# A transformer block on one core: norm rows of the second attention's projections moved to GpSimd, the copies of transposed rows to ScalarE

## What was changed

GpSimd writes the norm rows (`proj_norm`), between the gathers and, for the last three tiles, behind them. ScalarE negates the mean for it, makes the factor (`proj_rstd`) and copies the transposed rows (`proj_copy`). VectorE keeps the combine and the statistics (`end_stats`, which was there before), of which each tile now has a place of its own, and the key and value evictions, at new points of its order (`KV_AT`). Gathers have eight places and norm rows four, where there were four and two. The load of the first attention biases, whose place overlaps the new gather places, waits for the last combine.

```diff
+    yg8 = yg4 + [cf(arA, 16384 + 2048 * i, [1024]) for i in range(4)]
-    YGN = (4, 16)
+    YGN = (8, 16)
...
+    KV_AT = {5: (0, 0), 7: (0, 2), 10: (1, 0), 12: (1, 2)}
...
     def xrow(st, lt):
...
+        if st == 2 and lt % 4 >= 2:
+            return arC.ap()[:, ts(lt % 4 - 2, 1024)]
         return xtok[:, lt, :] if st == 3 else xn_tok[:, lt % 2, :]
...
+    def proj_rstd(a, lt):
+        a.wait_ge(sm["ln_aggr"], 17 + lt)
+        a.activation(endlog[:, lt:lt + 1], lnmv[:, lt, 1:2], AF.Ln,
+                     bias=eps2b[:], scale=1.00001).then_inc(sm["ln_log"], 1)
+        a.activation(endneg[:, lt:lt + 1], lnmv[:, lt, 0:1], AF.Copy,
+                     scale=-1.0)
+        a.wait_ge(sm["ln_log"], 17 + lt)
+        a.activation(endrstd[:, lt:lt + 1], endlog[:, lt:lt + 1], AF.Exp,
+                     scale=-0.5).then_inc(sm["ln_rstd"], 1)
+
+    def proj_norm(v, lt):
+        v.wait_ge(sm["ln_rstd"], 17 + lt)
+        if lt >= 4:
+            v.wait_ge(sm["ln_trans"], 32 + lt - 3)
+        v.tensor_scalar(xrow(2, lt), stream[:, lt, :], endneg[:, lt:lt + 1],
+                        endrstd[:, lt:lt + 1], op0=Alu.add, op1=Alu.mult
                         ).then_inc(sm["ln_norm"], 1)
+
+    def proj_copy(a, lt):
+        base = 2048 + (lt % 2) * 1024
+        a.wait_ge(sm["ln_trans"], 33 + lt)
+        a.activation(xnT[:, :, ts(lt)], psB_bf[:, base:base + 1024].rearrange(
+            "p (a c) -> p a c", a=8), AF.Copy).then_inc(sm["ln_copy"], 1)
 
     def ln_transpose(t, st, lt):
         base = 2048 + (lt % 2) * 1024
         t.wait_ge(sm["ln_norm"], st * 16 + lt + 1)
+        if st == 2 and lt >= 2:
+            t.wait_ge(sm["ln_copy"], 32 + lt - 1)
...
+        e.wait_ge(sm["f_res"], 16)
         e.dma_start(arA.ap()[:, EBASE:EBASE + 8192].rearrange(
...
         for i in range(2 * NLT):
             gather(i)
+            if f == 0 and i >= 7 and i % 2 == 1:
+                proj_norm(e, (i - 7) // 2)
+        if f == 0:
+            for lt in range(NLT - 3, NLT):
+                proj_norm(e, lt)
...
     def scalar_attn_b(e):
-        for lt in range(4):
-            ln_rstd(e, 2, lt)
+        proj_rstd(e, 0)
+        for lt in range(1, 4):
+            proj_rstd(e, lt)
+            proj_copy(e, lt - 1)
+        proj_copy(e, 3)
+        proj_rstd(e, 4)
+        proj_rstd(e, 5)
         e.wait_ge(sm["b_bias_ev"], 1)
         for c in range(4):
             for i in range(1, 9):
                 if c < 3 and i % 2 == 1:
-                    ln_rstd(e, 2, 4 * c + 4 + i // 2)
+                    if 4 * c + 6 + i // 2 < NLT:
+                        proj_rstd(e, 4 * c + 6 + i // 2)
+                    proj_copy(e, 4 * c + 4 + i // 2)
...
-        vector_combine(e, 0, 0)
-        e.wait_ge(sm["f_res"], 1)
-        ln_stats(e, 2, 0)
         for lt in range(NLT):
-            ln_norm(e, 2, lt)
-            if lt + 1 < NLT:
-                vector_combine(e, 0, lt + 1)
-                e.wait_ge(sm["f_res"], lt + 2)
-                ln_stats(e, 2, lt + 1)
-            ln_copy(e, 2, lt)
-            if lt >= 4:
-                vector_bkv(e, lt // 4 - 1, lt % 4)
+            vector_combine(e, 0, lt)
+            e.wait_ge(sm["f_res"], lt + 1)
+            end_stats(e, 2, lt, lt)
+            if lt in KV_AT:
+                vector_bkv(e, *KV_AT[lt])
+        vector_bkv(e, 2, 0)
+        vector_bkv(e, 2, 2)
         vector_bkv(e, 3, 0)
```

More of the change, by code:

```diff
@@ L186, in build_nc @@
     Ra = sbuf("Ra", [128, 2, 64], F32)
-    endlog, endrstd, endshift = (Sa[:, 0, ts(i, 16)] for i in range(3))
+    endlog, endrstd, endneg = (Sa[:, 0, ts(i, 16)] for i in range(3))
     bqk = sbuf("bqk", [128, 9], F32)
@@ L289, in build_nc @@
             + [xnTf.bitcast(F32)[:, ts(i, 1024)] for i in range(8)])
-    YGN = (4, 16)
+    yg8 = yg4 + [cf(arA, 16384 + 2048 * i, [1024]) for i in range(4)]
+    YGN = (8, 16)
     def ygslot(f, i):
-        return (yg4, yg16)[f][i % YGN[f]]
+        return (yg8, yg16)[f][i % YGN[f]]
     w1r = [arC.ap()[:, 0:4096], xnTf[:, 0:4096], xnTf[:, 4096:8192]]
@@ L465, in yg_pair @@
         if f == 0:
-            return sm["d_yg"][lt % 2], (lt // 2 + 1) * 32
-        return sm["d_yg"][lt % 8], ((8 if lt % 8 < 2 else 0)
+            return sm["d_yg"][lt % 4], (lt // 4 + 1) * 32
+        return sm["d_yg"][lt % 8], ((4 if lt % 8 < 4 else 0)
                                     + lt // 8 + 1) * 32
[L471 to L495, removed]
     def xrow(st, lt):
@@ L506, in xrow @@
                 xn_tok[:, q - 14, :])
+        if st == 2 and lt % 4 >= 2:
+            return arC.ap()[:, ts(lt % 4 - 2, 1024)]
         return xtok[:, lt, :] if st == 3 else xn_tok[:, lt % 2, :]
[L509 to L515, removed]
-                        ).then_inc(sm["ln_norm"], 1)
+    def proj_rstd(a, lt):
[13 more added lines that the diff above has]
+                        endrstd[:, lt:lt + 1], op0=Alu.add, op1=Alu.mult
+                        ).then_inc(sm["ln_norm"], 1)
+    def proj_copy(a, lt):
[3 more added lines that the diff above has]
+            "p (a c) -> p a c", a=8), AF.Copy).then_inc(sm["ln_copy"], 1)
     def ln_transpose(t, st, lt):
```

## The program it belongs to

```python
x = x + attn_a(layernorm(x))     # 16 heads, per token mix
x = x + ffn(layernorm(x))        # 8 experts of width 512, top 2, and a shared one
x = x + attn_b(layernorm(x))     # causal, 16 query heads, one key/value head
x = x + ffn(layernorm(x))

# ffn ends with, for each token:
expert_out = gate[0] * y[expert0] + gate[1] * y[expert1]
# attn_b begins with:
xn = layernorm(layernorm(x), ln_g, ln_b)
q = xn @ Wq                      # 1024 -> 1024
k, v = (xn @ Wkv) split in two   # 1024 -> 64 and 64
```

## Baseline

| what | value |
|---|---|
| time, median of 3 runs | 2085.84 us (2080.75 to 2086.53) |
| the profiled execution: time and span | 2093.69 us, 2092.1 us |
| spans of the 8 cores | 2034.3 to 2092.1 us |
| TensorE busy | 1574.5 us, 75% of the span |
| VectorE busy | 1240.6 us, 59% |
| ScalarE busy | 1104.3 us, 53% |
| GpSimd busy | 479.7 us, 23% |
| 1152 to 1178 us | TensorE 18.72 us of 26, VectorE 20.89, ScalarE 5.60, GpSimd 6.54 |
| 1204 to 1231 us | TensorE 20.11 us of 27, VectorE 21.68, ScalarE 7.04, GpSimd 3.78 |

### One profiled run, no edit

The page is one execution under the profiler, slowest core; times in us unless marked ns, Lnnn a source line. Parts: engine busy times, 40 slices in busy tenths (PEclk is TensorE's granted clock), DMA queues, the critical chain, the costliest instruction groups (busy, mean ns, idle before and its releaser), DMA issues.

```text
span 2092.1 us, 35397 instructions; the slowest of 8 cores (2034.3 to 2092.1 us)
## 1 busy us (share of the span) xinstructions
PE 1574.5 (75%) x11659; PEld 744.4 (36%) x11659; DVE 1240.6 (59%) x1797; ACT 1104.3 (53%) x1845; POOL 479.7 (23%) x411
## 2 busy tenths in 40 slices
PE   4775898899888966888882787877777659788820
PEld 1332222222222233255561344444443323555510
DVE  1664688888887665433336847787776653333335
ACT  3664899999999723012121227798995521111200
POOL 1000000000000074146552200000004630445551
PEclk9997888898888976899996999799999869998965
DMA  8012444433446311278976415111210121676779
GB/s 197 20 16 41 75 61 66 61 51 56 56 71 74 36 66 56 67 229 268 296 247 204 147 56 112 52 62 72 82 42 27 71 87 37 223 241 222 242 257 308
DMA packets 83201, 243.32 MB, mean 116 GB/s; under 512 B 25648, under 2 KB 30256, under 8 KB 74834
## 3 DMA queue, kind: packets, MB, share of 16 engines
q0 software_dynamic: 47648, 143.28, 29.4%
q1 hardware_dynamic: 33074, 89.38, 12.4%
q10 hardware_dynamic: 2304, 8.39, 1.0%
HBM read 321.76 MB, written 76.62 MB: 190 GB/s over the span
## 4 chain that ended last, share of the span: by engine, by line
PE 48%; issue 16%; ACT 14%; DVE 8%; DMA 6%; POOL 5%; another core or an unknown queue 1%; ACTq 0%; SPq 0%; DVEq 0%; POOLq 0%
PE psB L934 7%; ACT arC L1471 6%; PE psB L1095 6%; PE psA L1081 5%; ACT arD L1402 4%; PE psA L978 4%; PE psB L1056 3%; PE psA L1159 3%; POOL arA L558 3%; DMA xnT<-w_b,widx 2%; PE psA L1042 2%; PE psA L882 2%; PE psB L949 2%; PE psB L978 2%; DMA xnT<-ys,arC 2%
## 5 line engine op out<-in xcount | busy, mean ns | idle before, releaser
L1471 ACT ACTIVATE arC<-psA 128x1024 bf16<-128x1024 f32 (+1 forms) x320 | 264.8, 906 | 41.3 <-PE psA L1229 23.3
L1435 ACT ACTIVATE arA<-psA,b1all 128x128 bf16<-128x128 f32 x312 | 89.2, 368 | 349.8 <-PE psA L1081 168.2
L1869 DVE COPY arA<-psB 128x1024 f32<-128x1024 f32 x78 | 95.5, 1225 | 245.7 <-PE psB L1095 173.7
L934 PE MATMUL psB<-xnT,arC 128*128 128x512 bf16 x768 | 234.1, 398 | 7.2 <-DVE arA L1664 6.1
L1983 DVE TENSOR_TENSOR arD<-arC,arA 128x1024 bf16<-128x1024 bf16 (+1 forms) x320 | 189.6, 608 | 77.3 <-ACT arC L1471 63.1
L1402 ACT ACTIVATE arD<-psA 128x1024 bf16<-128x1024 f32 x171 | 214.6, 1255 | 31.3 <-PE psA L982 31.2
L558 POOL TENSOR_SCALAR arA<-stream,lnmv,Sa 128x1024 bf16<-128x1024 f32 x24 | 100.3, 4188 | 450.0 <-ACT Sa L552 450.0
L1686 DVE TENSOR_REDUCE Sa<-arC 128x1 f32<-128x1024 f32 x128 | 156.0, 1219 | 67.2 <-ACT arC L1408 65.7
L978 PE MATMUL psA<-arA 64*128 64x512 bf16 x342 | 143.7, 421 | 32.3 <-ACT arD L1402 17.9
L1686 DVE TENSOR_REDUCE Sa<-xn_tok 128x1 f32<-128x1024 f32 x128 | 155.9, 1218 | 15.4 <-ACT xn_tok L1408 10.7
L1229 PE MATMUL psA<-arA,arC 64*128 64x512 bf16 (+3 forms) x640 | 121.8, 372 | 38.8 <-ACT arC L1471 33.6
(11 more groups left out here) (346 smaller groups left out, 3086.4 us busy)
## 6 DMA issues: line engine op xcount, KB each, us to landing
ys<-arA SPq DMA_DIRECT2D x78, 512.0 KB
w_b<-W_t POOLq DMA_DIRECT2D x16, 1024.0 KB, 19.3
stream<-x SPq DMA_DIRECT2D x16, 512.0 KB, 12.8
arA<-tbl SPq DMA_DIRECT2D x8, 1024.0 KB, 5.7
out<-stream ACTq DMA_DIRECT2D x16, 512.0 KB
arC<-w_inT_t POOLq DMA_DIRECT2D x24, 256.0 KB, 3.8
xn<-arA SPq DMA_DIRECT2D x24, 256.0 KB, 2.0
arA<-tbl SPq DMA_DIRECT2D x8, 768.0 KB, 4.1
```

Of the source, the lines that this page charges most:

```text
L934: mm = e.matmul(ps, wring[:, j % 6, kk, :], xnT[:, kk, ts(lsub, 512)], start=(kk == 0), stop=(kk == 7))
L1471: e.activation(ering[:, r % 3, :, a:512], sbank(n)[:, :, a:512], AF.Exp, bias=-CSTAB, scale=0.125).then_inc(sm["b_exp"], 1)
```

## On the chip

Run time went down by 1.5%.

The changed kernel took 2055.77 us against 2086.19 us for the kernel before, medians on the same chip; the ratio is 0.9853, with a 95% interval of 0.9816 to 0.9890. The prediction was 2084 us with a range of 2075 to 2092 us.

The account below looks back on a forecast made before the run. GpSimd's cycle was taken as the limit: first row about 1129 us, 12 cycles 83, four rows 17, last row about 1229 against 1230.4, 22 us behind it unchanged; gain 0 to 3, so 2084 us, range 2075 to 2092.

Parts of the forecast that it names:

- TensorE waits for the norm row: Between about 1111 and 1253 us, the chain runs from projections to VectorE's next norm row and back; TensorE waits for it.
- some 22.4 us of projections: Behind the last norm row, written at 1230.4 us, projections end at 1252.8; these 22 us were forecast to stay.
- The same norm: Norm on GpSimd, 3.77 us at best, 4.44 median, 4.82 at most; beside a busy VectorE taken as 4.4 to 4.6.
- GpSimd with 6.8 to 7.0 us a tile: GpSimd's cycle of two gathers (2.4 us) and a norm row, forecast longer than VectorE's was and so the limit.
- the 6.4 us between two rows: Spacing of norm rows before the change, taken as VectorE's cycle, with combine 2.67 us and copy 0.67 us in it.
- the back-to-back rows at the end: Eight gathers stand ahead of GpSimd's first row, so its last four rows were forecast to come back to back.
- the sum: First row, twelve cycles and four last rows put the last row at about 1229 us against 1230.4; gain 0 to 3.
- The twelve cycles: GpSimd's cycles after the first row: 12 of 6.9 us, forecast as 83 us.
- the first row: First norm row of the stage, forecast at about 1129 us, as before the change.
- the last four rows: Final norm rows on GpSimd, forecast at about 4.2 us each, 17 us in all.
- VectorE's freed time: Time VectorE gains by losing row and copy, forecast to lie off the path.
- The clearly faster side of the forecast: Case in which GpSimd's rows run at 3.8 us: a cycle of 6.2 us and a time of about 2075 us.

## Afterwards

### Why the prediction was wrong

The main cause of the measured 30.4 us is that norm rows now follow each other every 4.97 us and not every 6.73 (15 steps, 26.4 us). Two things made them faster, and neither is small beside the other. In the kernel before, nine of the fifteen steps went round a loop of 6.38 us, longer at the ends of chunks: transposes and two query projections on TensorE, their evictions on ScalarE, the next tile's factor behind them, the row on VectorE. The change makes the factors up to two tiles ahead, and the loop is open. What then sets the pace is VectorE's own work, and that lost row and copy, 23.9 us in 16 tiles, while its combines grew by 6.0 us in all beside GpSimd: 1.1 us a tile net. GpSimd's row took 1.33 us and not the 4.4 to 4.6 of the prediction, so that moving the row off VectorE paid. The loop and its end are read from the traces; its share isn't measured alone, but behind the first combine the looser order was worth 8.7 us. The runs divide the 27.6 us by which the stage from the last expert result to the first exponential became shorter (150.0 to 122.4 us), one step after the other; in another order the shares differ, and each stage is one execution:

- 12.6 us for the looser order and the later load of the biases alone, with row and copy still on VectorE and four gather places (stage 137.4 us); 3.9 of them are ahead of the first combine, where the load no longer runs beside the first gathers. That last reading is from the traces; the load wasn't tried alone.
- 2.0 us for eight gather places (135.4 us). With rows in GpSimd's queue they are worth 10.1 us: the changed kernel with four places had a stage of 132.5 us.
- 7.2 us for the copy on ScalarE (128.2 us).
- 5.8 us for the row on GpSimd (122.4 us).

The prediction, step by step:

- It said that TensorE waits for the norm row and that some 22.4 us of projections follow the last one. This held for the kernel before: TensorE waited 2.2 to 2.3 us for each of the rows looked at, and from the end of the last row to the first exponential it was 24.3 us. In the changed kernel TensorE no longer waits for the last rows: its chain runs from 1197.85 us to the end of the projections on TensorE alone, while the last two rows start at 1201.94 and 1206.95. So the stretch behind the last row is 27.0 us, 2.7 longer, since TensorE had fallen behind.
- It said that GpSimd's row would cost what other norms on GpSimd cost, 4.4 to 4.6 us beside a busy VectorE. This is the step that failed most. Those norms subtract and multiply; the changed row adds a negated mean and multiplies, and took 1.19 to 1.66 us. With subtract put back in the changed kernel, and nothing else, it took 3.77 to 4.18 us and the stage was 139.4 us: 17.0 us from one operation code. "The same norm" was the same arithmetic, not the same instruction.
- It said that GpSimd with 6.8 to 7.0 us a tile would be the limit. It was so only in that variant with subtract, at 6.6 us a tile. In the changed kernel it waited for factors ahead of 12 of 16 rows, 20.7 us in all; only around the third and fourth row, 4.3 us apart, was it in the chain that ended last.
- It took the 6.4 us between two rows for VectorE's cycle, with combine and copy as parts of it, and GpSimd's 6.9 as longer. The 6.4 us were the loop through TensorE and ScalarE; with the factors ahead, row and copy still on VectorE and eight gather places, VectorE's work of a tile took 5.66 us without a wait. And one short stretch was read as the whole: over all sixteen rows the spacing was 6.73 us, with one step of 9.4 us where the factor came 2.7 us late behind ScalarE's evictions. This and the back-to-back rows at the end are why the variant with the dear row still beat the kernel before by 10.6 us, where the sum gave 0 to 3. In that variant the last row ended 115.0 us after the last result copy; the sum had about 123. The twelve cycles were mis-sized by 0.3 us each (3.5 us), the first row came 2.6 us sooner than "as before", and the last four rows took 15.5 us and not 17 (1.5 us).
- It said that VectorE's freed time was off the path. That followed from the step on GpSimd and fell with it: in the changed kernel the copy given back to VectorE cost 7.0 us of stage, the row 5.8.
- The clearly faster side of the forecast, 2075 us at a row of 3.8 us, was not far enough out either, since it let the price vary only within what subtracting rows showed.

### What to carry to other kernels

Before an operation is priced from another line of the profile, compare the whole instruction, its operation codes too; on GpSimd the two ways to write (x - mean) * factor differed by a factor of 2.9. When an engine's cycle carries waits for small results of another engine, follow the wait around: the small result may stand in that engine's order behind work that itself waits for the first engine. Making it a tile or two ahead can bring about as much as moving work away: here 12.6 us with no work moved, of which 3.9 may be the later bias load, against 13.0 for both moves. Read the pace of a stage from its first and last item, not from two neighbours.

### What the runs showed of the hardware

GpSimd's 128 x 1024 row from fp32 to bf16 took 1.19 us at best with add and multiply, and 3.77 us at best with subtract and multiply, in the same place of the same kernel. The Trainium skill, GPSIMD Engine Reference, section 4.1, puts an elementwise operation with one input at roughly line rate; at the page's 1.2 GHz, 1024 elements a partition are an estimated 0.85 us. The row with add took 1.4 times that, the row with subtract 4.4 times, and there the measurement decides.

Beside GpSimd's row VectorE's combine, which reads two fp32 operands from SBUF, grew from 1.28 to as much as 2.05 us, while the statistics stayed at 0.69 and 0.68 us; the row itself grew from 1.19 to as much as 1.66. The Trainium skill, SBUF — State Buffer, section "SBUF: two separate sides", says that such a VectorE operation and a GpSimd operation lock a shared port pair against each other for a whole instruction. The trace agrees on which operations suffer. It doesn't agree on the whole instruction: in the variant with subtract two combines took 4.17 us in all, 1.5 more than alone, and ended at 1166.30 us, before the row that had started during the first of them. That row ended at 1166.43 us and with 3.80 us was hardly longer than the shortest (3.77):

```profile
1162.13 4.17 DVE L1898 SCALAR_TENSOR_TENSOR stream<-arA,gwt,stream 128x1024 f32<-128x1024 f32 x2
1162.63 3.80 POOL L502 TENSOR_SCALAR xn_tok<-stream,Sa 128x1024 bf16<-128x1024 f32 x1
```

A load of 2 MB issued 0.7 us ahead of the first gathers goes with a first combine 3.6 us later (16.3 against 12.7 us after the last result copy, means of eight cores). The load wasn't moved alone, so that its part in this isn't shown.
